# A fused feed-forward kernel: the first pair of row blocks multiplied block by block, later sums chained in PSUM

## What was changed

Units 0 and 1 (the first pair of row blocks) compute each of the four output blocks as two plain block products summed in one PSUM bank (`multiply_first`): 96 matmuls in each unit for gate and up together, where the Strassen form has 84. They need no weight sums and no T operands; gelu and the product with up read the banks. B12 becomes an operand of its own. From unit 2 on, products 1, 6, 7 and 4 accumulate in one PSUM bank, with ScalarE copying the bank after products 1, 6 and 7; VectorE then makes three sums for gate and three for up, where it made five for each. The order of products, the order of steps on VectorE, ScalarE and GpSimd, and the queues and order of the first loads are new: the gate weights go first on the SyncE queue, `x` of the first half and the up weights on ScalarE's queue; the mixing matrices of tiles 4 to 7 come by direct DMA, and those of the other tiles are gathered. A table load for gelu is drawn to the start by a small activation.

```diff
 A11, A12, A22, S1, S2, S3, S4 = range(7)
-B11, B21, B22, T4, T1, T2, T3 = range(7)
+FIRST21, FIRST22 = A22, S1
+B11, B21, B22, T4, T1, T2, T3, B12 = range(8)
 FACTORS = {1: (A11, B11), 2: (A12, B21), 3: (S4, B22), 4: (A22, T4), 5: (S1, T1), 6: (S2, T2), 7: (S3, T3)}
 X, V, Z = range(3)
-BANK_OF = {1: X, 2: X, 6: V, 7: V, 4: V, 5: Z, 3: Z}
-OPENS = (1, 6, 5)
-PE_ORDER = ((GATE, 1), (GATE, 6), (UP, 1), 0, (UP, 6), (GATE, 5), 1, (GATE, 7), (UP, 5), 2, (UP, 7),
-            (GATE, 2), 3, (GATE, 4), (UP, 2), 4, (UP, 4), (GATE, 3), 5, (UP, 3), 6, 7)
-PRODUCT = {key: n for n, key in enumerate(k for k in PE_ORDER if type(k) is tuple)}
-SUM = {key: n for n, key in enumerate((("U2", GATE), ("U2", UP), ("U3", GATE), ("C22", GATE), ("U3", UP),
-                                       ("C22", UP), ("C21", GATE), ("C21", UP), ("C12", GATE), ("C12", UP)))}
+BANK_OF = {1: V, 6: V, 7: V, 4: V, 2: X, 5: Z, 3: Z}
+OPENS = (1, 2, 5)
 C22, C11, C21, C12 = range(4)
...
+QUAD_BANK = {C11: X, C21: V, C12: Z, C22: X}
+TERMS = {C11: ((A11, B11), (A12, B21)), C21: ((FIRST21, B11), (FIRST22, B21)),
+         C12: ((A11, B12), (A12, B22)), C22: ((FIRST21, B12), (FIRST22, B22))}
...
+UNIT_ORDER = ((GATE, 1), (UP, 1), 0, (GATE, 2), (UP, 2), 1, (GATE, 6), (UP, 6), 2, (GATE, 7), (UP, 7), 3,
+              (GATE, 5), (UP, 5), 4, (GATE, 4), (UP, 4), 5, (GATE, 3), (UP, 3), 6, 7)
+FIRST_ORDER = ((GATE, C11), "h0", (GATE, C21), "h2", (UP, C11), "h4", (UP, C21), "h6", (GATE, C12), (GATE, C22),
+               "turn", (UP, C12), "spread", (UP, C22))
+SECOND_ORDER = (0, 1, (GATE, C11), (GATE, C21), 2, (UP, C11), 3, (UP, C21), 4, (GATE, C12), 5, (GATE, C22), 6,
+                (UP, C12), 7, (UP, C22))
...
+KEPT_AT = {1: 0, 6: 1, 7: 2}
+QUAD_AT = {C11: 0, C12: 1, C22: 2}
...
+H_ORDER = (4, 5, 0, 1, 2, 3, 6, 7)
+DIRECT, PRODUCTS, SUMS, QUADS, TILES, OPERANDS = 8, 14, 6, 4, 8, 7
...
-                sp.dma_start(mix_pair[1][side * C:(side + 1) * C, tile, side, :],
...
-            for k in range(TILES // 2):
-                load_x(k)
+                             ).then_inc(mix_loaded[tile - 4], 16)
             load(0, GATE)
-            load(0, UP)
+            sp.wait_ge(who_held, 1)
+            sp.wait_ge(mix_cleared, 1)
+            for b in range(8, 16):
+                place_mix(b)
             for k in range(TILES // 2, TT // 2):
-                load_x(k)
+                load_x(nc.sync, k)
             load(0, DOWN)
...
-            for i in range(2, PAIRS):
...
+            pool.wait_ge(row_made, 2)
+            for t in range(4):
+                gather(t, t, mix_gathered[t // 2])
+            for t in range(4):
...
+            for k in (2, 0, 1, 3):
+                load_x(nc.scalar, k)
+            load_packed(nc.scalar, 0, UP)
...
-            def keep_product(u, kind):
-                act.wait_ge(product_done, product(u, kind, 1))
-                if u:
...
-                nc.scalar.activation(part[:, kind, 0, :], product_bank(kind, 1), ACT.Copy).then_inc(kept_done, 1)
+            def keep_product(u, n, kind):
+                act.wait_ge(product_done, product(u, kind, n))
+                if n == 1 and u > 2:
...
+                nc.scalar.activation(part[:, kind, KEPT_AT[n], :], product_bank(kind, n), ACT.Copy).then_inc(kept_done, 1)
...
+                if u < 2 or q == C21:
+                    act.wait_ge(product_done, product(u, GATE, 4 if u >= 2 else q))
...
+                    to = first[:, :] if q == C21 else part[:, GATE, QUAD_AT[q], :]
+                    nc.scalar.activation(to, quad_bank(GATE, q), ACT.Gelu_apprx_tanh, scale=unit).then_inc(gelu_done, 1)
...
-            weights_hi(0, UP, 3)
-            act.wait_ge(t_done, 3)
+            hidden_hi(0, B21)
+            place_mix(4, mix_gathered[2], 8)
+            for which in (B12, B22):
+                rescale(0, which)
+                hidden_hi(0, which)
+            act.wait_ge(units_ready, 1)
+            gelu(0, C11)
+            keep_one(0)
+            keep_one(1)
+            rescale(0, B11)
+            rescale(0, B21)
+            keep_one(2)
+            keep_one(3)
+            down_hi(0, 0)
+            down_hi(0, 1)
+            gelu(0, C21)
+            keep_one(4)
+            keep_one(5)
+            inter_hi(0, C11)
+            hidden_hi(0, T1)
             hidden_hi(0, T2)
-            hidden_hi(0, T1)
+            keep_one(6)
+            keep_one(7)
             hidden_hi(0, T3)
-            hidden_hi(0, B21)
...
+            down_hi(1, 1)
+            inter_hi(1, C22)
...
+                keep_product(u, 1, GATE)
+                keep_product(u, 1, UP)
+                if u == 2:
+                    for which in (T1, T2, T3, T4):
+                        hidden_hi(1, which)
+                gelu(u, C11)
+                if more and not even:
+                    weights_hi(i, UP, 1)
+                keep_product(u, 6, GATE)
+                keep_product(u, 6, UP)
+                inter_hi(u, C11)
+                if more and not even:
+                    weights_hi(i, UP, 2)
+                keep_product(u, 7, GATE)
+                keep_product(u, 7, UP)
...
             def differences(j):
-                b11, b12, b21, b22 = (h_full[:, 2 * k:2 * k + 2, t * N:(t + 1) * N] for k in range(2) for t in range(2))
-                nc.vector.tensor_tensor(t_stage[1], b22, b12, ALU.subtract).then_inc(t_done, 1)
-                nc.vector.tensor_tensor(b12, b12, b11, ALU.subtract).then_inc(t_done, 1)
-                dve.wait_ge(t_done, 4 * j + 2)
-                nc.vector.tensor_tensor(t_stage[0], b22, b12, ALU.subtract).then_inc(t_done, 1)
...
+                b11, b12, b21, b22 = (raw_of(j, which) for which in (B11, B12, B21, B22))
+                t1, t2, t3, t4 = (difference(which) for which in (T1, T2, T3, T4))
+                dve.wait_ge(h_scaled_done[j], 3)
+                dve.wait_ge(h_lo_done[0], 6 if j else LATE[B22] + 1)
+                nc.vector.tensor_tensor(t1, b12, b11, ALU.subtract).then_inc(t_done[j], 1)
+                dve.wait_ge(t_done[j], 1)
+                nc.vector.tensor_tensor(t2, b22, t1, ALU.subtract).then_inc(t_done[j], 1)
+                dve.wait_ge(t_done[j], 2)
+                nc.vector.tensor_tensor(t3, t2, b11, ALU.subtract).then_inc(t_done[j], 1)
+                dve.wait_ge(h_scaled_done[j], 4)
+                nc.vector.tensor_tensor(t4, b21, t2, ALU.subtract).then_inc(t_done[j], 1)
...
-            def sum_of(u, what, kind):
-                at = {"U2": 1, "U3": 2, "C22": 2, "C21": 0, "C12": 1}[what]
-                n = {"U2": 6, "U3": 7, "C22": 5, "C21": 4, "C12": 3}[what]
-                other = {"U2": 0, "U3": 0, "C22": 2, "C21": 0, "C12": 1}[what]
+                    operand_half(j, 1, which), raw_of(j, which), h_factor[:, j:j + 1], operand_half(j, 0, which),
...
+            def sum_of(u, q, kind):
+                n, copy = {C11: (2, 1), C22: (5, 7), C12: (3, 6)}[q]
...
-                nc.vector.tensor_tensor(part[:, kind, at, :], product_bank(kind, n), part[:, kind, other, :],
-                                        ALU.add).then_inc(sum_done, 1)
+                dve.wait_ge(kept_done, copied(u, copy, kind))
+                whole = part[:, kind, QUAD_AT[q], :]
+                nc.vector.tensor_tensor(whole, product_bank(kind, n), whole, ALU.add).then_inc(sum_done, 1)
...
+                gate = first[:, :] if q == C21 else part[:, GATE, QUAD_AT[q], :]
+                if u < 2 or q == C21:
+                    dve.wait_ge(product_done, product(u, UP, 4 if u >= 2 else q))
+                    up = quad_bank(UP, q)
...
+            shift(0, GATE, 0)
+            shift(0, GATE, 1)
+            mask(0, GATE)
             dve.wait_ge(scales_loaded, 16 * 3)
...
-            place_mix(0)
+            scale_units(0, GATE)
             scale(0, GATE, 0)
+            turn(0, GATE, 0)
             scale(0, GATE, 1)
...
-            place_mix(3)
-            largest_h(0, 0)
-            turn(0, UP, 0)
-            largest_h(0, 1)
-            turn(0, UP, 1)
             largest_h(0, 2)
             largest_h(0, 3)
             most_h(0)
+            turn(0, UP, 1)
+            h_across(0)
+            shift(0, DOWN, 0)
+            h_units(0)
+            shift(0, DOWN, 1)
+            hidden_lo(0, B11)
+            hidden_lo(0, B21)
+            mask(0, DOWN)
...
+            largest_h(1, 1)
+            inter(0, C11)
             differences(0)
-            h_across(0)
-            h_units(0)
-            hidden_lo(B11)
-            last_difference(0)
...
+                if n == 1:
+                    pe.wait_ge(gelu_done if kind == GATE else inter_done, quad(u - 1, C21))
+                elif n in (2, 5) and u == 2:
+                    pe.wait_ge(gelu_done if kind == GATE else inter_done, quad(1, C22 if n == 2 else C12))
+                elif n in (2, 5):
+                    pe.wait_ge(sum_done, summed(u - 1, C11 if n == 2 else C12, kind))
+                elif n in (6, 7, 4):
```

(228 more changed lines are left out.)

433 lines of the change are left out of this document (195 added, 238 removed).

## What the kernel has to compute

```python
w = weights[conditions]
h = jnp.einsum('bct,bcd->bdt', x, w)            # 2048 tokens of 512
gate = jnp.einsum('th,nh->tn', xt, Wg)          # Wg, Wu: 4096 x 512, decoded
up = jnp.einsum('th,nh->tn', xt, Wu)
gelu = jnp.tanh(0.7978845608028654 * (gate + 0.044715 * gate ** 3)) * gate * 0.5 + gate * 0.5
out = jnp.einsum('tn,hn->th', gelu * up, Wd)    # Wd: 512 x 4096
return x + out
```

## Baseline

| what | value |
|---|---|
| time, median of 3 runs | 1020.85 us (1020.69 to 1020.87) |
| time of the profiled execution | 1020.05 us |
| its span on the core | 1018.1 us |
| TensorE busy | 956.6 us (94%) |
| VectorE busy | 808.4 us (79%) |
| ScalarE busy | 336.9 us (33%) |
| GpSimd busy | 414.9 us (41%) |
| VectorE sums of products (L720) | 320, 686 ns each, 219.5 us |
| share of TensorE in the chain that ended last | 81% |

### Its profile

The page is one execution under the profiler, slowest core; times in us unless marked ns, Lnnn a source line. Parts: engine busy times, 40 slices in busy tenths (PEclk is TensorE's granted clock), DMA queues, the critical chain, the costliest instruction groups (busy, mean ns, idle before and its releaser), DMA issues.

```text
span 1018.1 us, 12574 instructions
## 1 busy us (share of the span) xinstructions
PE 956.6 (94%) x4364; PEld 445.0 (44%) x4364; DVE 808.4 (79%) x1188; ACT 336.9 (33%) x512; POOL 414.9 (41%) x370
## 2 busy tenths in 40 slices
PE   2594699999999999999999999999999999999998
PEld 2462244444444444444444444444444444444443
DVE  5977479878787979878787978878787988878666
ACT  0445233323333333423332333422333333423321
POOL 4522935435262525435162534425162534526100
PEclk9697899999999999999999999999999999999999
DMA  8120011101001011101001110101101110100003
GB/s 234 27 34 9 3 12 20 15 12 23 12 12 20 15 12 17 17 12 23 12 12 17 18 12 14 20 12 20 15 12 15 20 12 12 23 1 1 1 32 135
DMA packets 143870, 23.91 MB, mean 23 GB/s; under 512 B 139200, under 2 KB 139200, under 8 KB 143808
## 3 DMA queue, kind: packets, MB, share of 16 engines
q1 hardware_dynamic: 143120, 22.06, 12.4%
q10 hardware_dynamic: 432, 0.79, 0.3%
q0 software_dynamic: 256, 0.26, 0.2%
HBM read 18.89 MB, written 4.19 MB: 23 GB/s over the span
## 4 chain that ended last, share of the span: by engine, by line
PE 81%; DVE 10%; issue 4%; ACT 2%; POOL 2%; SPq 1%; DMA 0%; DVEq 0%; POOLq 0%
PE bank L913 27%; PE bank L915 26%; PE bank L914 26%; DVE w_col L639 2%; DVE part L733 2%; PE bank L905 1%; DVE acc L745 1%; POOL hidden L367 1%; ACT split L488 1%; DVE split L739 1%; DVE part L720 1%; DVE h_max L643 1%; SPq L262 1%; DMA scales<-L_ffn_gate_scales 0%; ACT h_full L543 0%
## 5 line engine op out<-in xcount | busy, mean ns | idle before, releaser
L913 PE MATMUL bank<-hidden,w_hi 128*128 128x512 f16 x896 | 342.5, 382 | 18.6 <-POOL hidden L367 13.7
L914 PE MATMUL bank<-hidden,w_hi 128*128 128x512 f16 x896 | 342.5, 382 | 0.0
L915 PE MATMUL bank<-hidden,w_lo 128*128 128x512 f16 x896 | 342.4, 382 | 0.0
L720 DVE TENSOR_TENSOR part<-bank,part 128x512 f32<-128x512 f32 x320 | 219.5, 686 | 68.7 <-PE bank L915 59.4
L745 DVE SCALAR_TENSOR_TENSOR acc<-bank,down_unit,acc 128x512 f32<-128x512 f32 x256 | 190.4, 744 | 95.8 <-PE bank L915 92.7
L913 PE MATMUL bank<-w_down,split 128*128 128x512 f16 x512 | 194.7, 380 | 11.6 <-DVE acc L745 11.6
L318 POOL TENSOR_TENSOR w_row<-codes,scale_now 128x512 f32<-128x512 f16 x92 | 99.9, 1106 | 258.6 <-DVE scale_now L613 258.6
L915 PE MATMUL bank<-w_down,split 128*128 128x512 f16 x512 | 194.6, 380 | 0.0
L914 PE MATMUL bank<-w_down,split 128*128 128x512 f16 x512 | 194.6, 380 | 0.0
L913 PEld LDWEIGHTS bank<-hidden,w_hi 128*128 128x128 f16 x896 | 88.7, 99 | 127.3 <-issue 23.9
L915 PEld LDWEIGHTS bank<-hidden,w_lo 128*128 128x128 f16 x896 | 88.3, 99 | 107.5 <-issue 3.3
(11 more groups left out here) (78 smaller groups left out, 722.9 us busy)
## 6 DMA issues: line engine op xcount, KB each, us to landing
acc<-x SPq DMA_DIRECT2D x8, 512.0 KB, 7.2
packed<-L_ffn_gate_W_packed SPq DMA_DIRECT2D x64, 64.0 KB, 2.0
packed<-L_ffn_up_W_packed SPq DMA_DIRECT2D x64, 64.0 KB
packed<-L_ffn_down_W_packed SPq DMA_DIRECT2D x64, 64.0 KB, 2.3
out<-acc SPq DMA_DIRECT2D x16, 256.0 KB, 2.0
scales<-L_ffn_gate_scales SPq DMA_DIRECT2D x64, 4.0 KB, 2.0
scales<-L_ffn_up_scales SPq DMA_DIRECT2D x64, 4.0 KB
scales<-L_ffn_down_scales SPq DMA_DIRECT2D x64, 4.0 KB, 2.2
```

The lines of the kernel that those rows point to most:

```text
L720: nc.vector.tensor_tensor(part[:, kind, at, :], product_bank(kind, n), part[:, kind, other, :], ALU.add).then_inc(sum_done, 1)
L913: nc.tensor.matmul(ps, a_hi, b_hi, start=(opens and n == 0), stop=False, skip_group_check=True)
L914: nc.tensor.matmul(ps, a_hi, b_lo, start=False, stop=False, skip_group_check=True)
L915: made = nc.tensor.matmul(ps, a_lo, b_hi_for_lo, start=False, stop=(n == len(terms) - 1), skip_group_check=True)
```

## Timing with the edit

Run time went down by 2.9%.

The changed kernel takes 990.82 us (median of 4 runs, 988.78 to 992.09) against 1020.77 us before (median of 4, 1020.68 to 1020.87): ratio 0.9705, 95% interval 0.9688 to 0.9721. The profiled execution took 990.9 us, its span on the core 988.5 us.

What follows compares the result with a forecast made beforehand. TensorE was taken as the bound, busy 492.0 of 495 us, with gains at the start: unit 2 at 117 us, 25 us earlier, plus 3 us won from unit 2 on, gave 992 us, range 980 to 1004.

Steps and rivals of the forecast that it cites:

- unit 1's waits of 9.5 and 6.4 us: Unit 1: both waits go, belonging to operands and weight sums the first pair no longer needs; the gaps also cost clock.
- The added matmuls: Units 0 and 1 on TensorE: 24 more matmuls, each 0.216 us from start to start, 5.2 us.
- I estimate 40 us for the new start: Before the first product, at 47.35 us: differences leave the path and mixing matrices leave VectorE, giving 40 us.
- The allowance for stalls: Before unit 2: 8 us for slow clock and the chain to unit 1's operands, 3 us for ScalarE's crowded order.
- unit 2 was forecast at 117 us: Start of unit 2: summed stages of 106 us plus 8 and 3 us give 117 us, 25 us earlier.
- I count 3 us won overall: From unit 2 on: TensorE's work stays the same, some of its 3 us idle in 495 us may go; 3 us won.
- The way to slower: Products 6, 7 and 4 wait for ScalarE's bank copies: 1.2 us per unit, 36 us over 30 units, 1031 us; slower 0.05.
- The 180 copies: ScalarE, each unit: four copies gained of about 593 ns, on an engine busy a third of the time.

## Looking back

### Why the prediction was right, and where its terms were off

The forecast was 992 us (980 to 1004), faster with chance 0.92; the kernel took 990.82 us against 1020.77.

- **The main cause was forecast.** The forecast said that unit 1's waits of 9.5 and 6.4 us, ahead of unit 2, go, since plain block products don't need the T operands of the first pair. From the first product to unit 2 the changed kernel takes 69.7 us where the kernel before took 94.6: 24.9 of the 29.6 us between the spans. Nearly all of it is unit 1, 31.2 us and not 54.5. The run that shows the mechanism keeps the block products but makes the T operands of the second half ahead of unit 1 and lets three of its products wait for them, with no other work added: unit 1's second product waits 14.2 us, unit 2 starts 15.6 us later, the time is 1001.0 us. Before unit 1, a T operand passes VectorE (the differences), ScalarE (the high part) and GpSimd (the low part) in turn; with block products only unit 3 reads it, and it is made while TensorE runs other products. The rest of the 24.9 us, some 9 us, was not isolated.
- **One wait was misread.** The forecast put the 9.5 us down to T operands. It ended with the low part of B11, a plain block of tokens that block products read too. In the changed kernel B11's high part is made straight from the unscaled tiles and its low part on VectorE, not GpSimd, and the wait is gone; putting that alone back was not tried. The forecast came out all the same: the next product needed T2, whose low part ended at 103.85 us, 16.4 us after unit 0's products: by the order of steps, TensorE would have stood until then with B11 ready as well. The 6.4 us wait hung on GpSimd, which made seven low parts, four of them of T operands, before the next weights.
- **Order alone would not have done it, as far as tried.** The kernel before with its seven products, but with the second half's high parts made directly and its low parts on VectorE instead of GpSimd, took 1011.4 us, 8.8 us better than before; its first wait in unit 1 fell from 9.5 to 3.0 us. From 90 to 111.5 us, in unit 1, VectorE was then busy for 20.9 of 21.5 us and late with a sum, for which TensorE waited 6.6 us.
- **The added matmuls cost what was said.** 24 at 0.216 us are 5.2 us, all on TensorE's path, since it has no gap there.
- **The start was mis-sized.** "I estimate 40 us for the new start" of the first product; it was 45.65. The step missed: on VectorE the changed kernel puts the shifts of the gate codes, whose loads land at 16.7 us, ahead of the maximum of the weight scales, and TensorE's hidden tiles stand in order behind that maximum. With the maximum put first again the first product came at 40.89 us and the time was 985.3 us.
- **The allowance for stalls was mis-sized the other way.** 8 us for the slow clock and the second half's chain, and 3 us for ScalarE's order, stood against 3.4 us lost, 2.5 of them in the twelve first matmuls at about 0.43 us; the chain cost nothing, as unit 1 started without a wait. That the two errors offset is luck: unit 2 was forecast at 117 us and started at 115.34.
- **"I count 3 us won overall" from unit 2 on was right by two errors.** The chained sums won 7 to 8 us, as I estimate: before, a down tile waited in each pair of units for VectorE to empty its bank, and two matmul starts lay 0.74 us apart instead of 0.216. With units 2 to 31 put back to the old form these waits returned and the kernel took 999.95 us, 9.1 us more. What the change lost is a wait new in unit 2: the differences of the second half (four of 1.22 us) run there on VectorE, ScalarE waits 4.30 us for the last of them, their high parts (3.90 us) then stand ahead of a gelu and the copies of the bank after product 6, and product 7 waits 3.24 us for the first of these copies; with matmuls at 0.43 us after it, that is 4.7 us. Only the whole chained form was undone, so order, banks and fewer sums are not told apart. ScalarE's rows ahead of that wait:

```profile
125.36 3.90 ACT L524 ACTIVATE hidden<-h_full 128x1024 f16<-128x1024 f32 x4 [4.30 <-DVE h_full L839]
129.16 0.71 ACT L589 ACTIVATE part<-part,gate_unit 128x512 f32<-128x512 f32 x1
129.77 1.06 ACT L577 ACTIVATE part<-bank 128x512 f32<-128x512 f32 x2
```

- **The way to slower** named ScalarE's copies holding up products 6, 7 and 4 in every unit. It happened once, to product 7 in unit 2; after 131 us TensorE has no wait for any engine. The 180 copies took 592 ns each, as forecast.
- **The loads.** With x, gate and up on one queue again the first product came 3.5 us later, and the kernel took 992.4 us, so the new queues are worth 3.25 us at the start of unit 2; the 1.6 us in the time is within the 3.3 us between executions of the changed kernel.

### What to carry to other kernels

A form with fewer products pays only where its operands are ready: at the start, and where one stage hands over to the next, count the chain that makes them (here differences, high parts, low parts on three engines in turn) against the matmuls saved; the plain form cost 5.2 us of matmuls, and with these counted in the stage was 24.9 us shorter, of which 15.6 went again when the T operands were put back ahead of unit 1. Where a first wait of an in-order engine is moved, ask what stands behind it on the next engine: three short steps that waited for a load, put ahead of one maximum, cost 4.7 us. Compare starts of matmuls as well as listed waits: a listed 0.36 us cost 0.53, and over half of a gain of 7 to 8 us was hidden by one wait listed at 3.2 us that cost 4.7.

### What the runs showed of the hardware

- A gap of the same length cost clock in one run and none in another. In the changed kernel, after the 3.24 us wait in unit 2, six matmuls lie about 0.43 us apart (the 1.2 GHz level; granted clock 0.84 from 130 to 140 us) before 0.216 returns; with the maximum of the weight scales put first it is so too, after 3.27 us. With the loads on one queue the same wait, 3.26 us, is followed by matmuls at full speed (granted clock 1.00 from 130 to 140 us), and that run wins back about 1.3 of its 3.25 us. The timeline of that run:

```profile
133.67 0.39 PE L1064 MATMUL bank<-hidden,w_hi 128*128 128x512 f16 x1 [3.26 <-ACT part L577]
133.90 0.38 PE L1065 MATMUL bank<-hidden,w_hi 128*128 128x512 f16 x1
134.11 0.38 PE L1066 MATMUL bank<-hidden,w_lo 128*128 128x512 f16 x1
```

  What decides it was not tried.
- The same kind of work, a two-input operation on 128x1024 values, took 1.22 us on VectorE (a difference, f32 result) and about 2.1 to 2.2 us on GpSimd (a low part, f16 result). The Trainium skill's page "GPSIMD Engine Reference", section "Elementwise — side-by-side cycle accounting", gives 1.96 times for an f32 addition of 2048; these rows agree in kind, at about 1.8.
